# Products of a chunk placed between mix and gram in TensorE's step

## The diff under test

The two rounds of products of chunk s-4 are issued behind mix and ahead of gram, instead of behind project. The wait for the copied turn, which gram had done for the second round, is now made explicitly in products, ahead of the second round.

```diff
@@ def products(u, h, i) @@
                     pe.wait_ge(t_ok, 4 * u + h + 1)
                     pe.wait_ge(xcol_ok, u + 1)
                 after(pe, zc_ok, NR * (4 * u + h))
+                if i == 1:
+                    pe.wait_ge(embt_ok, min(4 * u + h + 4, 4 * NU))
                 o_bank = (bank_z, bank_t)[i]
@@ TensorE's step @@
                 c = chunk(s, MIX_AT)
                 if c:
                     mix(*c)
+                pd = chunk(s, PROD_AT)
+                if pd:
+                    products(*pd, 0)
+                    products(*pd, 1)
                 c = chunk(s, GRAM_AT)
                 if c:
                     gram(*c)
                 c = chunk(s, PROJ_AT)
                 if c:
                     project(*c)
-                pd = chunk(s, PROD_AT)
-                if pd:
-                    products(*pd, 0)
-                    products(*pd, 1)
```

## The program it belongs to

```python
e = jnp.stack([tbl_f[ids[:, f]] for f in range(26)], axis=1)     # (2048, 26, 64)
x = layer_norm(dense_t @ Wd.T, gd, bd)                           # (2048, 128)
y = layer_norm(jnp.einsum('bnd,ed->bne', e, Ws), gs, bs)
y = jnp.einsum('bne,pn->bep', y, Wsi)
y = layer_norm(y, gsi, bsi)                                      # over the 32 vectors
T = jnp.concatenate([x[:, None, :], jnp.swapaxes(y, 1, 2)], axis=1)
Z = jnp.einsum('bnd,bmd->bnm', T, T)                             # 33 x 33 products
z = layer_norm(Z[:, TRIL_I, TRIL_J] @ Wl.T, gl, bl) * mask       # first 384 of 512 kept
h = jnp.concatenate([z, dense_t], axis=1)
h = jnp.maximum(h @ W_top1 + b_top1, 0.0)
h = jnp.maximum(h @ W_top2 + b_top2, 0.0)
y = h @ W_top3
```

## Baseline

| What | Value |
|---|---|
| time, median of 3 (755.01 to 768.86) | 759.5 us |
| profiled execution: its own time, its span | 761.98 us, 760.2 us |
| busy: PE, PEld, DVE, ACT, POOL | 583.8, 416.6, 441.3, 335.5, 395.6 us |
| chain that ended last, shares of the span | PE 54%, issue 15%, another core or an unknown queue 12%, ACT 11%, DVE 7% |
| mean granted clock of TensorE | 0.917 |

### Its profile

The page is one execution under the profiler, slowest core; times in us unless marked ns, Lnnn a source line. Parts: engine busy times, 40 slices in busy tenths (PEclk is TensorE's granted clock), DMA queues, the critical chain, the costliest instruction groups (busy, mean ns, idle before and its releaser), DMA issues.

```text
span 760.2 us, 11685 instructions
## 1 busy us (share of the span) xinstructions
PE 583.8 (77%) x4327; PEld 416.6 (55%) x4327; DVE 441.3 (58%) x806; ACT 335.5 (44%) x731; POOL 395.6 (52%) x420
## 2 busy tenths in 40 slices
PE   1548777686878689786887878786898778889978
PEld 1435454454556457554655556564666556557657
DVE  4297766674655556574655836575656656558600
ACT  1234544453444444553544535354436445446513
POOL 6675666565555635565554645566365645452000
PEclk9979989796989889998999989998889979988999
DMA  7611111111110110112011111111111110110000
GB/s 246 232 25 23 35 31 33 28 27 38 19 42 19 39 35 20 38 25 55 18 29 30 27 46 20 40 24 40 33 22 39 24 40 18 26 35 20 14 20 1
DMA packets 28152, 29.89 MB, mean 39 GB/s; under 512 B 9784, under 2 KB 20544, under 8 KB 27712
## 3 DMA queue, kind: packets, MB, share of 16 engines
q0 software_dynamic: 13312, 13.66, 9.4%
q1 hardware_dynamic: 14456, 15.29, 6.3%
q10 hardware_dynamic: 328, 0.20, 0.1%
HBM read 23.01 MB, written 0.01 MB: 30 GB/s over the span
## 4 chain that ended last, share of the span: by engine, by line
PE 54%; issue 15%; another core or an unknown queue 12%; ACT 11%; DVE 7%; DMA 1%; ACTq 1%; SPq 1%
PE bank_y L416 8%; PE bank_u L405 7%; PE bank_m L465 7%; PE bank_g L391 6%; PE bank_h L442 6%; PE bank_t L430 6%; ACT sq L662 5%; PE bank_z L430 4%; PE bank_m L526 4%; PE bank_t L382 2%; ACT zbig L675 1%; ACT embt L644 1%; DVE ssum L970 1%; DVE tt L963 1%
## 5 line engine op out<-in xcount | busy, mean ns | idle before, releaser
L314 POOL DMA_INDIRECT emb<-in_tables,ids x416 | 395.4, 950 | 297.4 <-issue 105.8
L662 ACT ACTIVATE sq<-tt 128x512 f32<-128x512 f32 x128 | 130.8, 1131 | 4.6 <-issue 2.4
L932 DVE TENSOR_TENSOR prod<-bank_g,emb 128x512 f32<-128x512 f32 (+1 forms) x64 | 37.7, 590 | 150.6 <-remote 80.9
L416 PE MATMUL bank_y<-us,proj 64*128 64x512 f32 x256 | 82.0, 720 | 32.7 <-issue 29.6
L442 PE MATMUL bank_h<-wz,zr 128*128 128x512 f32 x192 | 98.8, 633 | 6.3 <-issue 3.8
L405 PE MATMUL bank_u<-mix_w,emb 128*128 128x192 f32 (+4 forms) x512 | 91.9, 328 | 10.6 <-DVE emb L951 9.0
L405 PEld LDWEIGHTS bank_u<-mix_w,emb 128*128 128x128 f32 x512 | 86.2, 212 | 12.2 <-DVE emb L951 10.1
L391 PE MATMUL bank_g<-gram_w,embt 128*128 128x128 f32 x416 | 67.5, 306 | 26.1 <-ACT embt L644 19.3
L963 DVE TENSOR_TENSOR tt<-bank_y,biasc 128x512 f32<-128x512 f32 x128 | 82.0, 682 | 9.5 <-remote 6.0
L970 DVE TENSOR_REDUCE ssum<-sq 128x32 f32<-128x1024 f32 x64 | 78.0, 1218 | 12.4 <-issue 7.1
L980 DVE TENSOR_TENSOR tt<-tt,bank_z 128x1024 f32<-128x1024 f32 x64 | 78.1, 1221 | 2.2
(11 more groups left out here) (121 smaller groups left out, 678.7 us busy)
## 6 DMA issues: line engine op xcount, KB each, us to landing
emb<-in_tables,ids POOLq DMA_INDIRECT x416
zs<-zbig SPq DMA_DIRECT2D x62, 40.5 KB
zs<-zbig SPq DMA_DIRECT2D x62, 36.0 KB
dense<-in_dense SPq DMA_DIRECT2D x8, 256.0 KB
wfull<-in_wfull SPq DMA_DIRECT2D x1, 2048.0 KB
wz<-in_wrows SPq DMA_DIRECT2D x1, 1536.0 KB
w<-in_w SPq DMA_DIRECT2D x1, 1280.0 KB
zs<-zbig SPq DMA_DIRECT2D x62, 16.5 KB
```

The costliest lines, as they stand in the source:

```text
L314: pool.indirect_dma_start(emb[:, e, t, D * a:D * a + D], None, x_in["tables"], bass.IndirectOffsetOnAxis(ap=ids[:, col:col + 1], axis=0),) ...
L416: mm = pe.matmul(bank_y[a][:, :], proj[q, :], us[q, h % 2, :], start=True, stop=True)
L662: A(sq[:, GRP * a:GRP * a + GRP, :].rearrange("p (q w) v -> p q v w", w=WIDE), tt[:, u % 2, q0:q0 + n, C0:ZC, :], ACT.Square).then_inc(sq_ ...
```

## Measured

The edit cost 15.0% of the run time.

The changed kernel took 874.8 us (median of 10 runs, 868.6 to 880.8) against 762.2 us for the kernel before (median of 10): a ratio of 1.150, with a 95% interval of 1.144 to 1.156. The profiled execution took 869.8 us, its span is 868.0 us. Lines of code behind line 423 have moved down by two.

What follows compares the result with a forecast made beforehand. The prediction took the step to be bound by TensorE. From 759.5 us it subtracted 15 for waits given back and added 6 for new loop waits, giving about 750 us, range 734 to 769.

Steps and rivals of the forecast that it cites:

- TensorE sets the pace: TensorE's instructions run back to back through most of a step; it idles only for its own stalls or ScalarE's copies.
- balanced loop: Gram's end to products' start: 5.3 us for normalized rows and scaling of t, against 5.3 us of TensorE work meanwhile.
- Most of the 36 us of waits could go: TensorE's waits for ScalarE's copies of products (18.0 us) and copied turn (17.8 us); a third to a half counted, 12 to 18 us.
- new serial loop: Gram's end through normalization and scaling of t to products: waits of perhaps 0.1 us on average over 64 chunks, 6 us.
- adverse way: Gram, normalization, scaling of t, products become every step's period: 0.4 us more each, about 778 us; slower by over 2%: 0.17.

## Review

### Why the prediction was wrong

The prediction was 750 us, somewhat faster than before; the changed kernel took 874.8 us, 15.0% more (interval 14.4 to 15.6%).

**The main cause.** While the embedding gathers run, signals of TensorE's matmuls are held, by up to several microseconds behind the end that the record models. Before the change this fell mostly on the products and on what stands behind them; VectorE used gram's result over 1 us late in 20 of 52 chunks. The change put gram behind the products, and gram's result was used late in 49 of 52 chunks: its signal came 4.67 us late in the median, against 0.01 us before. VectorE's normalization, ScalarE's root and copies, and the turn then stand between gram's late signal and the start of the next step's gathers, because the gathers start on the turn's signal. Over 40 steps in the middle of the run, the time from the issue of one step's last gather to the next step's first rose from 2.85 to 5.72 us in the mean. The change also gave something back: the second half of a step's gathers waits for a signal of the products, and the time from the first half's last gather to it fell from 2.56 to 1.46 us. Together that is about the 1.70 us by which a step grew. Over the run the gathers' idle time grew by 100.6 us, of 107.8 us that the span grew. Four runs bear it out. With gathers left out behind the third unit, in both kernels, no signal was late any more, and the change added 0.31 us to a step and not 1.70. With the products behind gram but still ahead of project, gram's result was used late in only 5 of 52 chunks, and the kernel took 788.3 us against 767.2 us (one run of each). With the order of the change kept, and only the gathers started on gram's signal and not on the turn's, the kernel was 0.8% slower than the kernel before (ratio 1.0078, interval 1.0031 to 1.0125).

**"TensorE sets the pace" failed.** The prediction took the recorded matmuls, which run back to back through most of a step, for the limit. With few gathers the kernel before needs 7.79 us a step, not 11.07: TensorE's work fits into that, at a granted clock of 1.00 and not 0.92, and it does set the pace there (7.77 us of each step are busy). With all gathers the rest goes to the cycle of gathers, held signal, copies, turn and gathers again, and to the lower clock; the two were not separated. The trace had shown the hold: from 100 to 700 us copies of the products waited 99.2 us, and VectorE 73.9 us for gram's result, for a releaser called "remote", and one copy of the second products started 5.2 us after they had ended by the record. The prediction called such gaps stalls and did not ask what ended them.

**Modelled ends were taken for signals.** The forecast of a balanced loop counted 5.3 us from gram's end until products may start. The step from which it was read was one without a hold: VectorE started 0.04 us behind gram's recorded end. In the step shown of the changed kernel VectorE starts not at gram's recorded end (470.49) but at 475.25, and t is scaled at 480.42, 9.9 us behind gram's end and not 5.3. The sum had no term for the hold.

**"Most of the 36 us of waits could go" was half right, and worth nothing.** Gram's wait for the copied turn, 17.8 us, did go. The turn's wait for the copies of the products rose from 18.0 us in 600 us to 91.5 us in 700 us: the copies stand behind the root in ScalarE's order, and the root now waits for the held gram signal. Putting the copies ahead of the root gave back less than half (ratio 1.0885 and not 1.150); gram's result was then used late in 25 of 52 chunks, and the weight loads of mix waited 76.0 us for the normalized rows, against 46.8 us.

**The cost of the new serial loop was mis-sized.** The wait that the new order puts on TensorE was forecast at 0.1 us a step, 6 us in all. With few gathers TensorE's idle time does grow by just 0.10 us a step, but the same instructions, mix above all, also take 0.21 us longer by the record, so that the change costs 0.31 us a step, some 20 us. The prediction also named an adverse way, in which gram, normalization, scaling of t and products in series become the period of every step: 0.4 us a step and 778 us. It comes near this size; but it leaves out the larger part, which needs the gathers.

**What stays open.** Which property of the products lets the signals be held is not settled. With 128 columns of stationary data in place of 64, gram's signal was still 2.34 us late in the mean and the kernel took 919.7 us, so it is not the 64-column form; nor does a signal need to stand behind products of its own step, as gram's late results in the kernel before show. What ends a hold is not settled either. In 32 of the changed kernel's 49 late chunks VectorE started on gram's result after the gather issued last had landed, in 17 before that; in the kernel before, in 7 of 20 after it. Whether the issuing of the gathers or their transfers hold the signals, and by what path, no run shows. The mean granted clock fell from 0.917 to 0.864 with the change; its share of the loss was not measured by itself.

### What to carry to other kernels

Before work is moved ahead of something that others wait for, look in the trace at when its signals arrive, not only at when its matmuls end by the record: a wait that ends with "remote" on a single core is a sign that the two differ. Where gathers are started by a signal of the same loop, the gathers and all that lies between their landing and their next start are a cycle of their own, and all work that stands behind a signal held until their landing lengthens it. Here moving the start of the gathers to another signal left 0.8% of the 15.0% loss, without a change to the order of the matmuls.

### What the runs showed of the hardware

- While gathers ran, gram's signal in the changed kernel came up to 6.3 us later than the modelled end, and signals then came in a bunch: in the step shown three within 0.15 us (475.14 to 475.29), the first of them 0.1 us after the last gather's last packet. Once the last gather had landed, in the two kernels with few gathers, all 836 recorded signals of matmuls came within 0.03 us of their modelled ends.
- The hold does not always show as a late signal: with the gathers started by gram's signal, a delay up to the last gather's landing stood as gaps of 0.28, 0.45 and 0.83 us, named "issue", between gram's matmuls.
- With the change TensorE idled more (3.02 us a step against 2.19, over 40 steps), its mean granted clock fell from 0.917 to 0.864, and its busy time rose from 583.8 to 636.7 us with the same 4327 matmuls.
